# First attention with transposes in two 64-row halves, shared bank pairs, and VectorE's work regrouped

## The edit

The six R banks become three pairs ("duo"), one bank of a pair for each lane's scores. A transpose of a 128x128 block becomes two: rows 0 to 63 and rows 64 to 127 of the probabilities, each with 64 columns of output, into the two banks of a pair; lane 0 takes the left halves of both banks and lane 1 the right halves. TensorE now waits for both lanes ahead of a slot's first transpose, and ScalarE for both lanes' transposes ahead of a copy. In slots that both lanes share, VectorE takes both reciprocals, then both maxima, then the parts, and ScalarE makes both copies, then both exponentials. The rounding of projected queries and keys from the third part on moves from ScalarE to VectorE.

```diff
@@ banks
-        R = [[pb(f"R{l}{n}") for n in range(3)] for l in LANES]
+        duo = [ctx.enter_context(nc.psum_tensor(f"R{n}", [P, 2, SEQ], f32)) for n in range(3)]
+        R = [[t[:, l, :] for t in duo] for l in LANES]
...
+        def scores_bank(l, stage, n):
+            at = n + OFFSET * l if stage == A else n
+            return R[l][2 * at % len(R[l])]
+        def turned_halves(l, m, blocks):
+            at = m + LAG[A] + OFFSET * l
+            return duo[(2 * at + 1) % len(duo)][:, :, HALF * l:HALF * l + HALF_P * blocks]
+        def scored_before(l, at):
+            return min(max(at - OFFSET * l, 0), UNITS)
+        def turned_before(l, at):
+            return min(max(at - OFFSET * l - LAG[A], 0), UNITS)
@@ ScalarE
+            def copy_turned(l, n, other):
                 t = n - LAG[A] - 1
                 if 0 <= t < UNITS:
                     h, i = unit_a(t)
                     act.wait_ge(ta_done[l], t + 1)
+                    if 0 <= other - LAG[A] - 1 < UNITS:
+                        act.wait_ge(ta_done[1 - l], other - LAG[A])
...
-                    nc.scalar.activation(probs_t[l][:, h % PT_SLOTS_A, 0:i + 1, P * i:P * i + P],
-                                         turned_bank(l, A, t)[:, 0:P * (i + 1)].rearrange("p (j q) -> p j q", q=P), ACT.Copy).then_inc(pta_ready[l], 1)
+                    nc.scalar.activation(probs_t[l][:, h % PT_SLOTS_A, 0:i + 1, P * i:P * i + P].rearrange("p j (a c) -> p a j c", a=2),
+                                         turned_halves(l, t, i + 1).rearrange("p a (j c) -> p a j c", c=HALF_P), ACT.Copy).then_inc(pta_ready[l], 1)
...
-                if n % TILES == 1 and n // TILES + 2 < HEADS_A:
-                    keep_part(l, n // TILES + 2)
...
+            def both_a(n):
+                for l in LANES:
+                    copy_turned(l, n[l], n[1 - l])
+                for l in LANES:
+                    rest_a(l, n[l])
@@ VectorE
+            def round_and_split_part(l, c):
+                dve.wait_ge(qa_psum[l], c + 1)
+                nc.vector.tensor_copy(part_hi(l, c), part_bank(l, c)[:, :]).then_inc(part_rounded[l], 1)
+                dve.wait_ge(part_rounded[l], c - 1)
+                nc.vector.tensor_tensor(part_lo(l, c), part_bank(l, c)[:, :], part_hi(l, c).bitcast(f32), ALU.subtract).then_inc(qa_split[l], 1)
...
+            def both_a(n):
+                for l in LANES:
+                    prepare_a(l, n[l])
+                for l in LANES:
+                    invert_sum(l, n[l])
+                for l in LANES:
+                    mask_and_maximum(l, n[l])
+                for l in LANES:
+                    part_a(l, n[l])
@@ TensorE, scores
-                    if n >= LAG[A] + 2:
-                        pe.wait_ge(pta_ready[l], n - LAG[A] - 1)
-                    elif n >= len(R[l]):
-                        pe.wait_ge(max_ready[l], n - len(R[l]) + 1)
+                    if n == 0:
+                        pe.wait_ge(fused_split, FUSED_GROUPS)
+                    at = n + OFFSET * l
+                    turned = [turned_before(x, at - 1) for x in LANES]
+                    if turned[0] == 0:
+                        if n >= len(duo):
+                            pe.wait_ge(max_ready[l], n - len(duo) + 1)
+                    else:
+                        for x in LANES:
+                            if turned[x] and (len(units) == 1 or x == l):
+                                pe.wait_ge(pta_ready[x], turned[x])
@@ TensorE, transposes
-            def turn_a(l, n):
+            def turn_a(l, n, at, others):
                 m = n - LAG[A]
...
+                for x in others:
+                    if scored_before(x, at) > scored_before(x, at - 1):
+                        pe.wait_ge(max_ready[x], scored_before(x, at))
+                    elif turned_before(x, at - 2):
+                        pe.wait_ge(pta_ready[x], turned_before(x, at - 2))
+                to, of = turned_halves(l, m, i + 1), probs_a[l][:, m % P_SLOTS[A], :]
+                for j in range(i + 1):
+                    for half in range(2):
+                        rows = slice(HALF_P * half, HALF_P * half + HALF_P)
+                        mm = nc.tensor.transpose(to[:, half, HALF_P * j:HALF_P * j + HALF_P], of[rows, P * j:P * j + P], ident[rows, rows])
+                mm.then_inc(ta_done[l], 1)
```

More of the change, by code:

```diff
@@ L82 @@
 STACK_AT = [0, 5, 7, 23]
+HALF_P = P // 2
 HEAD_SLOTS = [8, PAD_FIRST_AT + 2]
@@ L231, in hybrid_kernel @@
         x_used, va_psum, va_ready = sems("x_used"), sems("va_psum"), sems("va_ready")
-        qa_psum, qa_ready, qa_split = sems("qa_psum"), sems("qa_ready"), sems("qa_split")
+        qa_psum, qa_ready, qa_split, part_rounded = sems("qa_psum"), sems("qa_ready"), sems("qa_split"), sems("part_rounded")
         sa_done, max_ready, exp_ready = sems("sa_done"), sems("max_ready"), sems("exp_ready")
@@ L283, in product_bank, with turned_bank @@
             return R[l][n % len(R[l])]
[L285 to L289, removed]
+        def scores_bank(l, stage, n):
+            at = n + OFFSET * l if stage == A else n
+            return R[l][2 * at % len(R[l])]
+        def turned_bank(l, m):
+            return R[l][(2 * (m + LAG[B]) + 1) % len(R[l])]
+        def turned_halves(l, m, blocks):
[5 more added lines that the diff above has]
+            return min(max(at - OFFSET * l - LAG[A], 0), UNITS)
         def run(head_a, unit_a, tail_a, head_b, unit_b, tail_b, both_a=None):
@@ L543, in step_a, with rest_a @@
                     act.wait_ge(ta_done[l], t + 1)
+                    if 0 <= other - LAG[A] - 1 < UNITS:
+                        act.wait_ge(ta_done[1 - l], other - LAG[A])
                     if h >= PT_SLOTS_A and i == 0:
                         act.wait_ge(pva_done[l], (h - PT_SLOTS_A) // 2 + 1)
-                    nc.scalar.activation(probs_t[l][:, h % PT_SLOTS_A, 0:i + 1, P * i:P * i + P],
-                                         turned_bank(l, A, t)[:, 0:P * (i + 1)].rearrange("p (j q) -> p j q", q=P), ACT.Copy).then_inc(pta_ready[l], 1)
+                    nc.scalar.activation(probs_t[l][:, h % PT_SLOTS_A, 0:i + 1, P * i:P * i + P].rearrange("p j (a c) -> p a j c", a=2),
+                                         turned_halves(l, t, i + 1).rearrange("p a (j c) -> p a j c", c=HALF_P), ACT.Copy).then_inc(pta_ready[l], 1)
+            def rest_a(l, n):
+                if (l, n) == (0, PREPARE_B_AT):
+                    act.wait_ge(alpha_ready, 1)
+                    nc.scalar.activation(decay[:, :], decay[:, :], ACT.Exp, scale=neg_alpha[:, 0:1]).then_inc(decay_ready, 1)
                 e = n - 1
@@ L563, in step_a @@
                     keep_pair(l, n // (2 * TILES) - 1)
+            def step_a(l, n):
+                copy_turned(l, n, n + OFFSET * (l or -1))
+                rest_a(l, n)
+            def both_a(n):
[3 more added lines that the diff above has]
+                    rest_a(l, n[l])
             def keep_quad(l, g):
@@ L582, in step_b @@
                     nc.scalar.activation(probs_tb[l][:, t // 2 % PT_SLOTS_B, :, P * (i % 2):P * (i % 2) + P],
-                                         turned_bank(l, B, t)[:, :].rearrange("p (j q) -> p j q", q=P), ACT.Exp, scale=-1.0).then_inc(ptb_ready[l], 1)
+                                         turned_bank(l, t)[:, :].rearrange("p (j q) -> p j q", q=P), ACT.Exp, scale=-1.0).then_inc(ptb_ready[l], 1)
                 if 0 <= m < UNITS and m % (2 * GROUP) == 3 and m > 2 * GROUP:
@@ L661, in tail_b @@
                 mixture(l, B, k)
-            run(head_a, step_a, tail_a, head_b, step_b, tail_b)
+            run(head_a, step_a, tail_a, head_b, step_b, tail_b, both_a)
         @block.vector
@@ L803, in finish_mix, with prepare_a @@
                                             ALU.add).then_inc(mixed[l], 1)
-            def step_a(l, n):
+            def prepare_a(l, n):
                 if (l, n) == (0, SPLIT_EXPERTS_AT):
@@ L811, in step_a, with invert_sum @@
                     prepare_b()
+            def invert_sum(l, n):
                 m = n - 2
@@ L816, in step_a, with mask_and_maximum @@
                     nc.vector.reciprocal(inverse_sum[l][:, m:m + 1], row_sum[l][:, m:m + 1]).then_inc(inverse_ready[l], 1)
+            def mask_and_maximum(l, n):
                 if n < UNITS:
@@ L824, in step_a, with part_a @@
                     hold(dve, dve_passed)
-                    nc.vector.tensor_tensor_reduce(out=probs_a[l][:, n % P_SLOTS[A], 0:cols], in0=scores_bank(l, n)[:, 0:cols], in1=causal[:, SEQ - cols:SEQ],
+                    nc.vector.tensor_tensor_reduce(out=probs_a[l][:, n % P_SLOTS[A], 0:cols], in0=scores_bank(l, A, n)[:, 0:cols], in1=causal[:, SEQ - cols:SEQ],
                                                    scale=1.0, scalar=3e38, op0=ALU.add, op1=ALU.min,
                                                    accum_out=neg_max[l][:, n:n + 1]).then_inc(max_ready[l], 1)
+            def part_a(l, n):
```

(36 more changed lines are left out.)

## The program it belongs to

```python
D = 128; H = 16; dk = dv = 64                 # x is (16, 512, 128)
def attn_a(x):                                # the first attention
    q, k, v = [(x @ W).reshape(B, S, H, 64) for W in (Wq, Wk, Wv)]
    scores = einsum('bqhd,bkhd->bhqk', q / sqrt(64), k)
    scores = scores + where(tril, 0.0, -inf)  # causal
    attn = softmax(scores, axis=-1)
    return x + einsum('bhqk,bkhd->bqhd', attn, v).reshape(B, S, H * 64) @ Wo
x = x + attn_a(layernorm(x))
x = x + ffn(layernorm(x))                     # 8 experts, 2 chosen for each token
x = x + attn_b(layernorm(x))                  # 16 heads of 8, scores times exp(-alpha * lag)
x = x + ffn(layernorm(x))
```

## Baseline

| what | value |
|---|---|
| measured time | 426.25 us, median of 3 (425.09 to 426.47) |
| the profiled execution's own time, and its span on core 2 | 425.79 us, 423.8 us |
| spans of the eight cores, granted clock | 420.7 to 423.8 us, 0.974 to 0.983 |
| PE, PEld busy | 383.0 us (90%), 283.0 us (67%) |
| DVE, ACT, POOL busy | 248.0 us (59%), 267.1 us (63%), 196.2 us (46%) |
| PE transposes of the first attention, L1113 | 320, 53.8 us busy, 288 ns mean |
| PE score products, L1098 | 384, 49.6 us busy, 350 ns mean |
| DVE mask and extreme, L825; ACT exponential, L555; ACT copy, L547 | 61.3, 72.9, 55.7 us |
| POOL product with the reciprocal, L419 | 67.8 us busy, 107.7 us idle before it |

### Profiler output for the unedited kernel

One profiled execution on the slowest core, in us unless ns is written; L12 is line 12 of the kernel. 1 busy time (PEld: TensorE's weight loads), 2 busy tenths in 40 slices (PEclk: granted clock), 3 DMA queues, 4 the chain that ended last, 5 costly groups with the idle time before them and its releaser, 6 DMA issues.

```text
span 423.8 us, 9034 instructions; the slowest of 8 cores (420.7 to 423.8 us)
## 1 busy us (share of the span) xinstructions
PE 383.0 (90%) x2868; PEld 283.0 (67%) x2868; DVE 248.0 (59%) x985; ACT 267.1 (63%) x692; POOL 196.2 (46%) x315
## 2 busy tenths in 40 slices
PE   1599998999999999999899757999999999996996
PEld 1466665566656655666788735887787877864885
DVE  1866744543554445430358776877686776834684
ACT  1368987988888888884036432676575675662364
POOL 1623433433343434441000339999799798640000
PEclk9999999999999999999999996999999999998699
DMA  7710000000000000000000028203000000000001
GB/s 168 208 39 2 0 2 2 1 2 0 2 2 1 3 2 0 2 1 2 2 0 2 1 57 183 61 23 79 2 3 2 1 3 1 2 2 2 1 2 50
DMA packets 10990, 9.68 MB, mean 23 GB/s; under 512 B 2336, under 2 KB 8384, under 8 KB 10944
## 3 DMA queue, kind: packets, MB, share of 16 engines
q1 hardware_dynamic: 9600, 8.25, 8.0%
q10 hardware_dynamic: 1344, 0.85, 0.8%
HBM read 4.38 MB, written 0.52 MB: 12 GB/s over the span
## 4 chain that ended last, share of the span: by engine, by line
PE 72%; DVE 7%; ACT 7%; issue 6%; POOL 5%; DMA 2%; SPq 0%; DVEq 0%; POOLq 0%; ACTq 0%
PE R L1192 13%; PE O L1078 9%; PE R L1181 7%; PE R L1113 7%; PE O L1156 7%; PE R L1098 7%; ACT units L555 4%; PE O L970 3%; PE O L1143 3%; PE O L972 2%; PE O L971 2%; POOL units L419 2%; DMA tokens<-in 2%; PE O L1008 2%; PE R L970 2%
## 5 line engine op out<-in xcount | busy, mean ns | idle before, releaser
L419 POOL TENSOR_SCALAR units<-units,inverse_sum 128x128 f32<-128x128 f32 (+3 forms) x128 | 67.8, 535 | 107.7 <-DVE inverse_sum L816 107.7
L825 DVE CUSTOM_DVE_ANT_0 units<-R,causal 128x128 f32<-128x128 f32 (+3 forms) x128 | 61.3, 480 | 82.0 <-issue 71.2
L582 ACT ACTIVATE probs_t<-R 128x512 f32<-128x512 f32 x128 | 75.5, 600 | 51.9 <-PE R L1192 46.4
L879 DVE CUSTOM_DVE_ANT_0 units<-R,decay 128x512 f32<-128x512 f32 x128 | 85.6, 691 | 34.8 <-issue 29.7
L428 POOL TENSOR_SCALAR units<-units,max_b 128x512 f32<-128x512 f32 x128 | 87.7, 703 | 16.0 <-DVE max_b L879 15.7
L1192 PE MATMUL R<-ident,units 128*128 128x128 f32 x512 | 77.7, 275 | 1.8 <-DVE max_b L879 1.4
L555 ACT ACTIVATE units<-units,neg_max 128x128 f32<-128x128 f32 (+3 forms) x128 | 72.9, 570 | 5.0 <-DVE neg_max L825 5.0
L1192 PEld LDWEIGHTS R<-ident,units 128*128 128x128 f32 x512 | 63.2, 142 | 12.6 <-issue 4.4
L1181 PE MATMUL R<-k_pad,parts 128*128 128x512 f32 x128 | 62.2, 493 | 4.3 <-POOL k_pad L409 4.3
L547 ACT ACTIVATE probs_t<-R 128x128 f32<-128x128 f32 (+3 forms) x128 | 55.7, 440 | 4.3 <-PE R L1113 4.3
L1113 PE MATMUL R<-ident,units 128*128 128x128 f32 x320 | 53.8, 288 | 4.8 <-POOL units L419 2.7
(11 more groups left out here) (135 smaller groups left out, 557.9 us busy)
## 6 DMA issues: line engine op xcount, KB each, us to landing
parts<-heads_a SPq DMA_DIRECT2D x32, 128.0 KB, 2.4
heads_a<-in SPq DMA_DIRECT2D x2, 512.0 KB, 9.2
tokens<-in SPq DMA_DIRECT2D x2, 256.0 KB, 6.8
probs_t<-in ACTq DMA_DIRECT2D x2, 256.0 KB, 6.7
probs_t<-in SPq DMA_DIRECT2D x2, 256.0 KB, 9.4
wo_sb<-in SPq DMA_DIRECT2D x1, 512.0 KB, 10.6
out<-tokens SPq DMA_DIRECT2D x4, 128.0 KB, 1.9
decay<-in SPq DMA_DIRECT2D x1, 448.0 KB, 6.7
```

Source lines behind the costliest of these rows:

```text
L419: nc.gpsimd.tensor_scalar(probs_a[l][:, m % P_SLOTS[A], 0:cols], probs_a[l][:, m % P_SLOTS[A], 0:cols], inverse_sum[l][:, m:m + 1], 1.0, A ...
L582: nc.scalar.activation(probs_tb[l][:, t // 2 % PT_SLOTS_B, :, P * (i % 2):P * (i % 2) + P], turned_bank(l, B, t)[:, :].rearrange("p (j q) ...
L825: nc.vector.tensor_tensor_reduce(out=probs_a[l][:, n % P_SLOTS[A], 0:cols], in0=scores_bank(l, n)[:, 0:cols], in1=causal[:, SEQ - cols:SEQ ...
L879: nc.vector.tensor_tensor_reduce(out=logits_b[l][:, e % P_SLOTS[B], :], in0=scores_bank(l, e)[:, :], in1=decay[:, first:first + SEQ], scal ...
```

## Forecast, written ahead of the run

The prediction took the first attention to be bound by TensorE's chain of small groups, a loop through VectorE, GpSimd and ScalarE close behind. It summed 426.3 - 6 - 3 - 6 - 3 + 2 = 410 us, range 397 to 427.

## Timing with the edit

The edit cost 2.0% of the run time.

The changed kernel takes 434.3 us against 426.3 us; the ratio is 1.0196 (95% interval 1.0168 to 1.0224), so it is about 2% slower, where faster was forecast. Two further executions, in which one die ran at a granted clock of 0.80 to 0.86, are left out of both numbers.

A forecast was written before the change was run, and what follows sets the result against it.

The forecast's parts named there:

- the rounding on VectorE: First attention: ScalarE loses 28 roundings of 0.60 us, VectorE gains as many of about 0.69 us; 3 us gained.
- Reciprocals first: First attention: both sequences' reciprocals precede the maxima, GpSimd scales sooner; 0.2 us in half of 64 slots, 6 us gained.
- Half transposes: First attention: 320 transposes become 640 halves; side by side 17.6 us comes back, a third counted, 6 us gained.
- The coupling: First attention: a copy waits for both sequences' transposes, and both share banks; 2 us lost.
- Scores and transposes in one shape: First attention: same 64 rows, so array need not empty between them; 0.1 us in 32 slots, 3 us gained.
- The way to slower that was named: TensorE transposes: a half's weight load costs a whole one's, 0.22 instead of 0.11 us a block; about 432 us; slower 0.18.

## Review

### Why the prediction was wrong

**The main cause: the rounding on VectorE.** The prediction gave the move of 28 roundings from ScalarE to VectorE a gain of 3 us, since VectorE "has the room" (it had been busy for 19 us of 40). It noted that the roundings would stand behind the maxima, and priced that at nothing. That step failed, in its sign. With the rounding alone put back on ScalarE the kernel took 416.0 us against 434.3 us: in the changed kernel the move costs 18.4 us, more than the whole loss of 8 us. VectorE has the room on average, not where it was used. In a slot with parts (queries or keys just projected, to be rounded and split) TensorE wants the maxima for its next transposes and, right after, the split parts and the free O bank for the product of values and probabilities, within about 2.4 us of the slot's scores. With the rounding on ScalarE two engines share this: ScalarE rounds while VectorE waits for the scores, and VectorE needs 1.9 us for maxima and subtractions. With the rounding on VectorE it is 3.4 us in a row. The first sequence's product then starts 3.0 us after the scores instead of 2.4; the second sequence's stands for 1.90 us instead of 0.44 where nothing else fills the time.

As long a piece of useless work on VectorE behind the parts gave 419.2 us, and in the middle of the stage four slots took 10.45 us as without it: there it isn't the amount of work that costs. With the parts put ahead of the maxima the kernel took 430.4 us: the wait moved to the maxima (1.41 us), the twelve rounds of four slots from about 40 us on got no shorter, and the 4 us came ahead of them. Between the changed kernel (core 7) and the one with the rounding on ScalarE (core 4), 14.6 us of the difference lie in these twelve rounds, 132.5 against 117.9 us, and 2.7 us ahead of them. No run separates the waits from the clock that fell behind some of them.

The price is that of the move within this change. In the kernel before, the rounding on VectorE together with VectorE's new order, without halves or shared banks, took 431.5 us, 5 us more.

**Reciprocals first: a gain came with the new order, by another way.** It was forecast as 6 us, by GpSimd scaling sooner. That wait was never so large: in the kernel before, TensorE waited 1.6 us in all for GpSimd between 40 and 180 us, in six waits. On top of the half transposes, with the rounding on ScalarE, the grouped order of VectorE and ScalarE brought 9.4 us (425.4 to 416.0 us). But in the profile the wait that shrank is TensorE's for the maxima, 15.8 to 7.9 us between 40 and 180 us, which the kernel before hardly had (0.5 us). The grouping mends what the shared banks cause more than what the kernel before suffered from; reciprocals, maxima and ScalarE's copies weren't moved one without the other.

**Half transposes: TensorE's part came in full, the time did not.** A third of 17.6 us was counted. In the trace a block takes 0.06 us in two halves against 0.11 us whole, and the group's busy time fell from 53.8 to 34.8 us, by 19 us. But the halves alone, with the shared banks that they need, gave 425.4 us, 0.9 us less than before. A slip in the working changed nothing: two transposes in 0.43 us and six in 0.87 us leave 0.2 us for a group's start, not 0.3.

**The coupling was too cheap at 2 us.** With the halves alone TensorE waited 15.8 us for maxima in 140 us, against 0.5 us. The pair of banks makes each sequence's transposes wait for both maxima. This took nearly all that the halves gave until the order was grouped, if that wait is what ate it; the halves were not run without the shared banks.

**Scores and transposes in one shape: in the direction forecast, but not timed alone.** Before, a group of scores at 80.97 us began 0.06 us before the end of the transposes ahead of it (80.16 us and 0.87 us long, core 5). After, at 86.31 us, it began 0.20 us before their end (85.97 us and 0.54 us long, core 5). The ends are modelled. The page TensorEngine Tiling (Array Packing) of the Trainium skill, section Key Properties, says that a change of tiling mode drains TensorE; this pair of rows agrees.

**The way to slower that was named did not happen.** It was that a half's weight load costs as much as a whole one's, so that each block pays twice. One load does last as long, 143 ns against 141 ns, but loads of halves run side by side:

```profile
L1113 PEld LDWEIGHTS R<-ident,units 128*128 128x128 f32 x320 | 33.8, 141 | 23.5 <-issue 10.9
L1185 PEld LDWEIGHTS R<-ident,units 64*128 64x128 f32 x640 | 29.6, 143 | 23.5 <-issue 14.8
```

All 640 halves take 29.6 us (the second line, after) and the 320 whole ones took 33.8 us (the first, before); sixteen loads of 64x128 take 0.60 us, under 0.04 us each. The page TensorE: Matmul & The Clock Gate of the Trainium skill, section LDWEIGHTS, has a load go by its columns alone, 128 columns over 1.2, which is 107 ns. Six whole loads in 0.64 us (125.44 us, core 2, before) agree with it; for loads of halves in a row the measurement differs, and it decides. The kernel is slower for a reason that the prediction had counted as a gain.

**The clock took a part.** In one execution the changed kernel's cores at a granted clock of 0.98 spanned 425.5 and 425.7 us and the one at 0.948 spanned 432.0 us; the kernel before had every core between 0.974 and 0.983 and 420.7 to 423.8 us. So 2 to 5 us of the loss are there at the same clock, and the rest of the slowest core's loss goes with the lower clock. It follows the waits: the kernel with the rounding on ScalarE had cores at 0.970 to 0.982 in its profiled execution.

**A near hit that is luck.** Without the 3 us for the rounding the forecast adds up to 413 us, and the kernel without that move took 416.0 us. The other terms did not come as they were counted, so the nearness says nothing for them.

### What to carry to other kernels

Room on an engine is to be read in the slot in which the work is to be done: list what must leave that engine before the next wait of the bottleneck, and add the lengths up; a busy share of half says nothing of it. Two engines that each do one step of a hand-over can be worth more than a relief of the busier one. Where buffers are shared by two streams to gain speed, the order of the engine that frees them has to be grouped as well, and each piece is to be timed alone: here one piece of the change hid 10 us of gain behind a loss of 18.

### What the runs showed of the hardware

Transposes of 64 rows into two banks run side by side: 0.06 us for a block in two halves against 0.11 us for a whole one, though there are twice as many instructions and each loads 128 columns of weights. So do their weight loads: sixteen take 0.60 us, though one lasts 143 ns.

The granted clock fell after TensorE had idled, in the changed kernel, core 5 (3 us a row; the columns are those of the stretches above):

```profile
33.00:36.00 3.00, 2.66 (x34) 1.85 (x32) 1.84 (x6) 1.82 (x6) 0.00 (x0) 1.00 0.03 5
36.00:39.00 3.00, 0.50 (x9) 0.26 (x7) 2.96 (x12) 0.99 (x4) 0.82 (x3) 1.00 0.00 0
39.00:42.00 3.00, 2.33 (x21) 1.91 (x18) 1.84 (x12) 3.00 (x12) 2.59 (x5) 0.64 0.00 0
42.00:45.00 3.00, 3.00 (x28) 2.00 (x27) 0.75 (x5) 0.99 (x6) 0.72 (x2) 0.79 0.00 0
```

From 36 to 39 us TensorE was busy for 0.50 us of 3, waiting 2.50 us for a maximum behind VectorE's roundings (1.05 us at this place on core 5 with the rounding on ScalarE), and then the mean grant was 0.64 and 0.79, between the two levels of 1.2 and 2.4 GHz. The kernel before ran all three microseconds of that stretch (3.00 busy) and kept 1.00. A wait at the start of a stage is thus paid twice. The kernel with useless VectorE work shows it as well: four slots in the middle last as long as without that work, yet 40 to 80 us ran at 0.91 against 1.00 (cores 1 and 4).

The same is seen once TensorE is in its stride. On each of the eight cores of the changed kernel TensorE waited three times for 1.89 or 1.90 us ahead of a product of values and probabilities between 50 and 180 us. Behind ten of these 24 waits the product took 3.9 to 4.1 us instead of 2.37 us; behind the waits of 0.57 us and less it never did. Cores 6 and 7, where this happened twice, were the slowest, at 431.9 and 432.3 us. With the rounding on ScalarE no wait ahead of this product was longer than 0.45 us, and none of these products was slow.
